# Attention over sorted edges: where VectorE loads the block span of the next chunk

### What is the reference?

```python
def _L0_gnn_ref(feat, src, dst, W, attn_src, attn_dst, pos_attn_src, pos_attn_dst):
    N, E, H, D, P = (6250, 100000, 4, 64, 16)
    content = feat[:, :-P]
    pos = feat[:, -P:]
    ft = (content @ W).reshape(N, H, D)
    ...
    e = (s_src + p_src)[src] + (s_dst + p_dst)[dst]
    e = jax.nn.leaky_relu(e, negative_slope=0.2)
    emax = jax.ops.segment_max(e, dst, num_segments=N)
    ex = jnp.exp(e - emax[dst])
    denom = jax.ops.segment_sum(ex, dst, num_segments=N)
    a = ex / denom[dst]
    msg = ft[src] * a[:, :, None]
    out = jax.ops.segment_sum(msg, dst, num_segments=N)
    h = out.reshape(N, H * D)
    return h + feat
```

### What was edited?

VectorE gets two pairs of registers. The first block and the end block of chunk 0 are loaded into one pair before the loop. Inside the inner loop, behind the issue of the second message multiply of a pass, VectorE loads the two numbers of the next chunk into the other pair; at the start of a chunk it uses the pair that is there. The load is thus made once for each pass (244 times, and once before the loop) and not once for each chunk (196 times). The table gets one more entry, set to 1, for the chunk behind the last one.

```diff
@@ prepare
             pool.memset(c.sel[:, :, :], 0.0)
+            pool.memset(c.spans[:, 2 * NB:], 1)
...
-            sp.dma_start(c.spans[0:1, :], c.span_d.rearrange("(o s) c -> o (s c)", o=1)).then_inc(span_moved, 16)
+            sp.dma_start(c.spans[0:1, 0:2 * NB], c.span_d.rearrange("(o s) c -> o (s c)", o=1)).then_inc(span_moved, 16)
@@ attend_bounded, VectorE
+                ahead = [[dve.alloc_register(f"{c.phase}_{n}{u}") for n in ("low", "high")] for u in range(2)]
+
+                def look_ahead(sc, u):
+
+                    for reg, value in zip(ahead[u % 2], load_span(dve, c, sc)):
+                        dve.reg_mov(reg, value)
+
+                look_ahead(0, 0)
                 with dve.Fori(0, z.NB // NR) as i:
                     for u in range(NR):
                         sc = NR * i + u
-                        lo, hi = load_span(dve, c, sc)
+                        lo = dve.snap(ahead[u % 2][0], min_val=0, max_val=T - 1)
+                        hi = dve.snap(ahead[u % 2][1], min_val=1, max_val=T)
                         with dve.Fori(lo, hi) as b:
...
                                                   spread(weight[:, h, 0:KV, :].unsqueeze(3), [P, KV, H, HD]), ALU.mult).then_inc(msg_ready, 1)
+                            look_ahead(sc + 1, u + 1)
                             dve.reg_add(r, r, 1)
@@ gnn_experts
-            c.spans = c.sb(front, "spans", [1, 2 * z.NB], I32)
+            c.spans = c.sb(front, "spans", [1, 2 * (z.NB + 1)], I32)
```

### What did one profiled run look like?

One profiled execution on the slowest core, in us unless ns is written; L12 is line 12 of the kernel. 1 busy time (PEld: TensorE's weight loads), 2 busy tenths in 40 slices (PEclk: granted clock), 3 DMA queues, 4 the chain that ended last, 5 costly groups with the idle time before them and its releaser, 6 DMA issues. The chain is left out here.

```text
span 5679.5 us, 95932 instructions
## 1 busy us (share of the span) xinstructions
PE 3937.6 (69%) x17778; PEld 2580.0 (45%) x17779; DVE 2380.4 (42%) x6377; ACT 1587.4 (28%) x4088; POOL 3308.5 (58%) x3481
## 2 busy tenths in 40 slices
PE   3466676676766666422699557888888777876867
PEld 2345555555555555312466424444444444443434
DVE  3455556666666666644122522232232233322322
ACT  1133444444444444311232501111111111111112
POOL 0277777777666666233222167665666766676674
PEclk8688889889898988755899868999999999998998
DMA  2244444443333333111422575554445555565564
GB/s 78 67 107 108 108 107 108 107 107 103 97 95 92 92 91 85 39 39 39 123 90 89 195 206 159 136 139 128 129 133 148 149 141 138 145 162 145 149 160 107
DMA packets 430354, 659.37 MB, mean 116 GB/s; under 512 B 220062, under 2 KB 287757, under 8 KB 430183
## 3 DMA queue, kind: packets, MB, share of 16 engines
q0 software_dynamic: 195008, 576.06, 36.3%
q1 hardware_dynamic: 199662, 50.18, 4.2%
q10 hardware_dynamic: 35641, 32.63, 1.8%
HBM read 597.26 MB, written 62.19 MB: 116 GB/s over the span
## 5 line engine op out<-in xcount | busy, mean ns | idle before, releaser
L1775 POOL DMA_INDIRECT sums_and_experts_rows<-rows_sums,sums_and_experts_idx x1664 | 1595.2, 959 | 797.5 <-issue 493.0
L567 POOL DMA_INDIRECT attend_bounded_rows<-rows_attention,attend_bounded_idx x1568 | 1482.2, 945 | 837.0 <-issue 605.8
L787 PE MATMUL attend_bounded_accp<-attend_bounded_msg,attend_bounded_oh 128*128 128x260 f32 x3904 | 1159.1, 462 | 346.7 <-DVE attend_bounded_msg L849 344.0
L787 PEld LDWEIGHTS attend_bounded_accp<-attend_bounded_msg,attend_bounded_oh 128*128 128x128 f32 x3904 | 891.7, 234 | 538.6 <-issue 363.7
L1824 PE MATMUL sums_and_experts_accp<-sums_and_experts_rows,sums_and_experts_oh 128*128 x1658 | 622.9, 404 | 505.3 <-issue 214.1
L1963 ACT ACTIVATE sums_and_experts_hid<-sums_and_experts_up,all_aff 128x512 f32<-128x512 f32 (+1 forms) x416 | 311.0, 752 | 1121.5 <-PE sums_and_experts_up L1865 627.9
L746 ACT ACTIVATE attend_bounded_msg<-attend_bounded_rows,attend_bounded_msg 128x64 f32<-128x64 f32 x1952 | 519.3, 337 | 287.9 <-DVE attend_bounded_msg L846 278.2
L1824 PEld LDWEIGHTS sums_and_experts_accp<-sums_and_experts_rows,sums_and_experts_oh 128*128 x1658 | 164.2, 99 | 842.8 <-issue 785.3
L2062 DVE TENSOR_TENSOR sums_and_experts_oh<-sums_and_experts_nodes,all_dst_all 128x256 f32 x829 | 355.6, 429 | 360.8 <-issue 249.1
L1825 PE MATMUL sums_and_experts_accp<-sums_and_experts_rows,sums_and_experts_oh 128*128 x1658 | 474.7, 286 | 0.0
L849 DVE TENSOR_TENSOR attend_bounded_msg<-attend_bounded_rows,attend_bounded_weight 128x768 f32<-128x768 f32 x488 | 465.4, 954 | 16.9
(11 more groups left out here) (261 smaller groups left out, 3940.3 us busy)
## 6 DMA issues: line engine op xcount, KB each, us to landing
sums_and_experts_rows<-rows_sums,sums_and_experts_idx POOLq DMA_INDIRECT x1664, 3.1
attend_bounded_rows<-rows_attention,attend_bounded_idx POOLq DMA_INDIRECT x1568
experts_gelu_rows<-slot_rows SPq DMA_DIRECT2D x28, 516.0 KB, 3.8
src_runs<-src_units SPq DMA_DIRECT2D x829, 1.0 KB
collect_y<-results POOLq DMA_DIRECT2D x14, 896.0 KB, 7.1
rows_sums<-collect_thirds SPq DMA_DIRECT2D x7, 1344.0 KB, 5.1
sums_and_experts_own<-turned_rows ACTq DMA_DIRECT2D x53, 128.0 KB, 3.1
rows_attention<-project_rows SPq DMA_DIRECT2D x7, 910.0 KB, 4.3
```

Source lines behind the costliest of these rows:

```text
L567: pool.indirect_dma_start(rows[u][:, k, :], None, tab, bass.IndirectOffsetOnAxis(ap=idx[u][:, k:k + 1], axis=0)).then_inc(gathered[u][k * ...
L787: last = pe.matmul(accp[:, 0:H * A], oh[u % 2][h][:, k, :], msg[h][:, k, :, :].rearrange("p h a -> p (h a)"), start=(h == 0 and k == 0), s ...
L1775: pool.indirect_dma_start(rows[k][:, u, :], None, tab, bass.IndirectOffsetOnAxis(ap=idx[:, u, k:k + 1], axis=0)).then_inc(gathered[u], 16)
```

### How fast was the old version?

| what | us |
|---|---|
| median of 3 runs | 5696.82 |
| lowest and highest run | 5688.95, 5700.53 |
| profiled execution, its own time | 5681.31 |
| profiled execution, its span | 5679.5 |
| VectorE busy in the span | 2380.4 (42%) |
| TensorE matmuls busy in the span | 3937.6 (69%) |
| GpSimd busy in the span | 3308.5 (58%) |
| the attention gathers alone (line 567, 1568 of them) | 1482.2 |
| start of the first and of the last operation of line 824 | 255.2, 2352.5 |

### What was expected?

GpSimd's gathers bind the attention stage until about 1,250 us, then the VectorE, TensorE, ScalarE, VectorE chain; saving 85 x 0.5 x 0.8 = 34 us there gave 5,663 us, range 5,632 to 5,690.

### What happened to the run time?

New time over old: 1.0043, so close to no change.

| | us |
|---|---|
| changed kernel, median of 5 runs | 5719.36 (5717.12 to 5721.18) |
| kernel before, median of 5 runs, same comparison | 5694.15 (5688.95 to 5700.53) |
| ratio, 95% interval | 1.0043 [1.0028, 1.0058] |
| span of the profiled execution, before and after | 5679.5, 5715.3 |

What follows compares the result with a forecast made beforehand.

Steps and rivals of the forecast that it cites:

- The step that failed: Past 1,250 us, about 85 chunks, half of them with TensorE waiting for VectorE, at 0.8 us each: 34 us saved.
- The mechanism that was forecast: At chunk starts, loads issued behind the 0.95 us second multiply are hidden, shortening VectorE's gap by 0.8 us likeliest.
- 34 us was forecast: Saving at chunk starts past the gather-bound part: 85 chunks x 0.5 with TensorE waiting x 0.8 us.
- The estimate: The two register loads take 0.5 to 1.1 us of VectorE's gap before a chunk's first operation, 0.8 us likeliest.
- The cap: Most the change can regain at chunk starts: TensorE's 93.9 us of waiting less about 40 us that stay, some 54 us.
- The repeated load falls where TensorE is the later one: In chunks with two blocks, the new register moves and repeated load fall where TensorE is later than VectorE.
- The way named as the strongest one towards slower: Loads between blocks outlast the multiply, delaying 48 second blocks' one-hots by 0.5 us: 24 us more, about 5,721; slower's chance 0.06.

### Why was the prediction wrong?

The forecast was 5,663 us, 0.6% faster; measured were 5719.36 us against 5694.15. The change lets VectorE load the next chunk's block span behind its last multiply, so that a chunk's first operation starts earlier. The step that failed is the one that took TensorE's clock as given: it counted half of the chunks after 1,250 us as ones where TensorE waits for VectorE, priced those at 0.8 us each, and treated the share of long message products (5.43 in place of 3.75 us, at half clock) as fixed. Half was right for the kernel before (TensorE waited for the one-hots at 50 of the last 97 chunk starts), but the change itself moved that share: with it every pass there meets half clock, and TensorE waits for them at no chunk start.

- **Main cause: TensorE's granted clock.** Before, it stood at 0.88 to 0.92 after 1,250 us, and 66 of the last 133 passes met a stretch at half clock; with the change it is 0.80 and all 133 do. 21 passes over a chunk's second block, 6.98 us long at full clock, turned into 8.51 us, which is 32 us, and first blocks stayed at 8.5 us in spite of the earlier start. With products on TensorE that nothing reads, put into its idle time, the clock stands at 0.96 to 1.00 in both kernels, and the same change gains 33 us (5656.14 to 5623.15 us). So the clock, and not the loads' own cost, turns the gain into a loss.
- **The mechanism that was forecast is real, at full clock.** The earlier start takes 0.50 us off a first block (8.52 to 8.02 us) with the clock held up. That over 97 blocks is the gain that was sought. That 34 us was forecast and 33 us came with the clock held is chance: it is some 48 us gained at 97 chunk starts less 14 us lost in second blocks, and some 6 us of it come from the clock, which was held a little better in the changed kernel.
- **The loads were sized too small.** The estimate was 0.5 to 1.1 us, from a gap of 0.45 us in which the same loads seemed to fit on ScalarE. There the pair takes 1.2 us (2003.57 to 2004.78), and its first half lies behind multiplies that still run, so the gap showed only the rest. On VectorE, in the kernel before, a pair of them, with the address arithmetic and the bound checks that each brings, holds the sequencer from 2004.61 to 2006.09 us, 1.5 us, of which the two reads are 0.3 us each. These are the lines of the second load of each pair:

```profile
L545 DVEq FUSED_REGOPS  x392: 64/137/197, 254.1 to 2351.8; - x196
...
L545 DVEq TENSOR_LOAD <-all_spans x196: 297/304/318, 254.2 to 2351.4; - x196
...
L545 DVEq SEQ_ASSERT  x196: 23/23/23, 254.7 to 2352.0; - x196
```

  They do not fit behind a multiply of 0.95 us: the gap at a chunk's start shrank by 0.5 us (2.30 to 1.81, medians), not by 0.8.
- **The cap was read a little low.** Of TensorE's 93.9 us of waiting, 33 us and not about 40 are the short waits between the halves, which leaves some 61 us in place of 54. The forecast did not hang on it.
- **"The repeated load falls where TensorE is the later one" was wrong too, but small.** Second blocks start their first operation 1.46 us behind the multiply, where they started 0.08 us ahead of its end; with the clock held up that is 0.52 us on such a pass at full clock (6.99 to 7.51 us).
- **The way named as the strongest one towards slower gave 5,721 us, close to the measured time, but for another reason.** It had the loads hold up the second blocks by 0.5 us each, and that is not what the 25 us are. With the loads moved out of the inner loop, so that nothing holds them up, the kernel still took 5722.69 us, and the clock was still 0.80.

What stays open is how the earlier start brings the steady rhythm. In it passes of 8.4 and 8.7 us alternate, each with one stretch at half clock and TensorE setting the pace. Putting the start back by 0.36 us with one more load (2.17 us behind the multiply) cut the stretches from 227 to 175, so the start matters; but the time stayed at 5717.14 us, and what TensorE must do in a pass for the clock to stay up was not isolated.

The Trainium skill, page "TensorE: Matmul & The Clock Gate", section "A second HAM failure mode: psum-queue depth-cycling", tells of a kernel whose TensorE idles so often for short times between groups of products that the clock goes back and forth between its two levels. The trace agrees: TensorE's longest waits in these passes are 1.1 to 1.6 us, and the clock falls once in each pass.

### What carries over to other kernels?

Where an engine's granted clock is well under 1 and moves back and forth within a loop, do not take the share of slow instructions from the profile as a constant when another engine's timing changes: price the change at either level. To find out what a change is worth by itself, run both kernels with idle-time work that holds the clock up; here that turned a loss of 25 us into a gain of 33 us, and was worth more than the change (43 us on the kernel before). A register load should be priced from the sequencer's records, with the arithmetic and checks around it.

### What did the runs show of the hardware that was not expected?

Extra work made the stage shorter: in the kernel before, eight more products for a chunk of one block made TensorE busier (160.8 us in place of 136.2 in the 200 us from 1,250 us), the granted clock there rose from 0.91 to 0.99, and the whole kernel took 5656.14 us in place of 5698.92. A load into a register that nothing reads left no record in the trace, and with one addition that reads it all 196 were there (0.32 us each), so a delay made of a load has to be used by something.
